# A recommendation tower on one core: the step's order rebuilt, index rows loaded once, and row gathers held until both interaction products are done

## The chip, the cores and the metric

The kernel runs on one core of one Trainium2 chip. The metric is device time in microseconds (us), lower is better. Before the change the median of 3 runs is 461.99 us (460.21 to 462.63).

## The reference, cut to what matters

There are 2048 samples. Each has a dense row of 128 numbers and 26 indices, one into each of 26 tables of 128-wide rows (the largest table has 125000 rows, others 12500, 1250 or 1000).

```python
e = stack([tbl_f[ids[:, f]] for f in range(26)], axis=1)      # (2048, 26, 128)
combined = concatenate([dense[:, None, :], e], axis=1)         # 27 features
inter = einsum('bnd,bmd->bnm', combined, combined)[:, I, J]    # 351 pairs per sample
h = concatenate([dense, inter, dense], axis=1)                 # 607
h = maximum(h @ W_top1 + b_top1, 0.0)                          # 512
h = maximum(h @ W_top2 + b_top2, 0.0)                          # 256
y = h @ W_top3                                                 # (2048, 1)
```

All is float32. The matrix products of the network and of the table look-up are done on halves split into a high and a low part, so that single-pass products keep the precision.

## The kernel before, in words

A tile is 128 samples; a step takes two of them, side 0 and side 1, so there are 8 steps. The 18 larger tables are "cold": their rows are gathered from memory by indirect transfers that GpSimd issues, one instruction for each table and tile, 36 in a step (`gather`, L312 to L320). The 8 smallest tables are "hot": they stay on the chip, and a look-up is a product of a table with a one-hot matrix that VectorE makes (`onehots`, L676) and TensorE multiplies (`hot_table`, L339 to L351, 132 products in a step). ScalarE copies their results to `featT` (`copy_hot`, L575).

For each tile TensorE transposes the dense row and the 18 gathered blocks in five groups of up to four (`transpose_group`, L357), through three accumulator banks `bankT` that ScalarE and VectorE empty (`copy_group`, L547 to L553). Then the interaction products, the gram: 128 small float32 products (`products`, L368 to L383), four of them, one for each 32 rows, side by side; each is recorded as two matmuls and two weight loads, so 512 of each in a step. VectorE transposes the gram (L693) and copies the useful pairs together (L699), TensorE transposes them (`transpose_pairs`), ScalarE and VectorE split them into high and low (L581, L707). The network follows: layer 1 (48 products), bias and relu on ScalarE (L588), split on VectorE (L714, L716), layer 2 (24 products), layer 3, and the result row.

Each engine has its own order, written out by hand. On TensorE step i begins with the transposes of side 0, then halves of the gram of side 0 lie between the blocks of layer 1 **of step i-1**; then the transposes of side 1, layer 2 of step i-1, quarters of the gram of side 1 between the first hot tables of step i+1, and the other hot tables. Step 0 and the last step are written out; steps 1 to 6 are a loop. In the last step layer 1 begins on side 0 while side 1 is not ready, in banks of its own.

GpSimd gathers for side s of step i+1 once the transposes of side s of step i are done (L330) and the index block of that side has come. SyncE's queue loads, in each step: the indices of the hot tables, one megabyte `ids_wide` (L262), after all one-hots of the step before; the index block of each side (L253) after that side's gathers have landed; and the dense rows (L258).

Of the kernel before, what the change touches and what calls it, by code (L numbers as in the profile page):

```python
# [4 lines left out]
P = 128  # L5
# [29 lines left out]
def dlrm_tower(nc, cold_ids, hot_ids, dense, cold, hot, w_dense, w_pairs, b1, w2, b2, w3, out):  # L35
# [60 lines left out]
    def on_scalar(q):  # L96


        return q % 2 == 0

    ctx = ExitStack()
    with ctx:
# [9 lines left out]
        idx = [sb(f"idx{s}", [P, NC - 1], int32) for s in range(SIDES)]  # L112
# [4 lines left out]
        pairs = sb("pairs", [P, PLACES])  # L117
# [21 lines left out]
        stages = sb("stages", [P, max(sum(widths), B)])  # L139
        y_row = stages[0:1, 0:B]  # L140
        places = [stages[:, 0:widths[0]], stages[:, widths[0]:sum(widths)], hid1_whole[:, :, :].rearrange("p m b -> p (m b)"),
# [3 lines left out]
        gram = ctx.enter_context(nc.psum_tensor("gram", [P, S, S], fp32))  # L145
        bankZ = pb("bankZ")
        bankH = [pb(f"bankH{k}") for k in range(2)]

        idx_loaded = [sem(f"idx_loaded{s}") for s in range(SIDES)]
        gathers_begun = sem("gathers_begun")  # L150
# [32 lines left out]
        last1_full = sem("last1_full")  # L183
        last1_whole = sem("last1_whole")
        last1_high = sem("last1_high")
        last1_ready = sem("last1_ready")
        last2_full = sem("last2_full")
        last2_ready = sem("last2_ready")
# [3 lines left out]
        ids_t = cold_ids.rearrange("(t p) f -> t p f", p=P)  # L192
# [38 lines left out]
        def last_hidden1_bank(m):  # L231

            return (*bankH, *bankT[1:])[m]

        def last_hidden1_at(m):
            return last_hidden1_bank(m)[:, 0:SB]

        def hidden2_at(m):
            return bankH[0][:, m * SB:(m + 1) * SB]

        def last_hidden2_at(m):
            return (bankH[0], bankZ)[m][:, 0:SB]
# [7 lines left out]
        def _(sp):  # L250
            def load_ids(i, side):
                t = i * SIDES + side
                sp.dma_start(idx[side][:, :], ids_t[bass.ds(t, 1), :, :].rearrange("a p f -> p (a f)"))\  # L253
                  .then_inc(idx_loaded[side], 16)

# [16 lines left out]
            load_ids(0, 0)  # L272
# [5 lines left out]
            load_whole(1)  # L278
            load_dense(0, 0)
            load_ids(0, 1)  # L280
# [5 lines left out]
            with sp.Fori(0, STEPS - 1) as i:  # L286

                sp.wait_ge(onehot_ready, (i + 1) * HOT)
                load_ids_wide(i + 1)
                for side in range(SIDES):  # L290

                    for q, group in enumerate(GROUPS):
                        gathered = len([slot for slot in group if slot])
                        sp.wait_ge(rows_loaded[side][q], i * (16 * gathered) + 16 * gathered)
                    load_ids(i + 1, side)

                    k, count = filled(i, side, 0)
                    sp.wait_ge(bankT_full[k], count)
                    load_dense(i + 1, side)
            sp.wait_ge(y_taken, STEPS + 1)  # L300
# [4 lines left out]
        def _(pool):  # L305
# [6 lines left out]
            def gather(i, side):  # L312
                for q, group in enumerate(GROUPS):
                    for slot in group:
                        if slot:
                            f = slot - 1
                            nc.gpsimd.indirect_dma_start(  # L317
                                rows[side][:, slot, :], None, cold[f][:, :],
                                bass.IndirectOffsetOnAxis(ap=idx[side][:, f:f + 1], axis=0),
                            ).then_inc(rows_loaded[side][q], 16)  # L320

            for side in range(SIDES):
                pool.wait_ge(idx_loaded[side], 16)
                gather(0, side)
            with pool.Fori(1, STEPS) as i:
                for side in range(SIDES):
                    pool.wait_ge(idx_loaded[side], i * 16 + 16)

                    k, count = filled(i - 1, side, len(GROUPS) - 1)
                    pool.wait_ge(bankT_full[k], count)  # L330

                    nc.gpsimd.sem_inc(gathers_begun, 1)
                    gather(i, side)

        @block.tensor
        def _(pe):
# [31 lines left out]
            def products(i, side, part):  # L368


                if part == 0:

                    upto = VISITS.index(("T", side, len(GROUPS) - 1))
                    for k in range(NT):
                        pe.wait_ge(bankT_free[k], i * per_step[k] + (before_loop[k] + BANK[:upto + 1].count(k)))
                x = featT[side]
                for g in range(part * S // 4, (part + 1) * S // 4):
                    for a in range(P // S):
                        at = (a * S + g) * N
                        last = nc.tensor.matmul(gram[a * S:(a + 1) * S, g, 0:N - 1], x[:, at:at + S],  # L380
                                                x[:, at + 1:at + N], start=True, stop=True)
                if part == 3:
                    last.then_inc(gram_full, 1)  # L383
# [15 lines left out]
            def layer1(i, m):  # L399
# [5 lines left out]
                if m == M1 // 2:  # L405
                    pe.wait_ge(y_taken, i + 1)
# [7 lines left out]

            EARLY = (0, 1)

            def last_bank_free(i, m):
                if m == 1:
                    pe.wait_ge(y_taken, i + 1)
                if m >= 2:  # L420

                    k = bankT.index(last_hidden1_bank(m))
                    pe.wait_ge(bankT_free[k], i * per_step[k] + (before_loop[k] + BANK[:SIDES * len(GROUPS)].count(k)))

            def layer1_early(i, m):

                pe.wait_ge(pairsT_ready, i * SIDES + 1)
                pe.wait_ge(denseT_ready, i * SIDES + SIDES)
                last_bank_free(i, m)
                o, w = last_hidden1_at(m), slice(m * P, (m + 1) * P)  # L430
                three_products(o, [wd[x][:, w] for x in range(2)], [denseT[x][:, :] for x in range(2)], True, False)
                for c in range(C):
                    three_products(o[:, 0:P], [wp[x][:, c, w] for x in range(2)],
                                   [pairsT[x][:, c, 0:P] for x in range(2)], False, False)

            def layer1_late(i, m):

                w = slice(m * P, (m + 1) * P)
                if m == 0:
                    pe.wait_ge(pairsT_ready, i * SIDES + SIDES)  # L440
                if m in EARLY:
                    at = slice(P, SB)
                else:
                    at = slice(0, SB)
                    last_bank_free(i, m)
                    three_products(last_hidden1_at(m), [wd[x][:, w] for x in range(2)],
                                   [denseT[x][:, :] for x in range(2)], True, False)
                for c in range(C):
                    last = three_products(last_hidden1_at(m)[:, at], [wp[x][:, c, w] for x in range(2)],
                                          [pairsT[x][:, c, at] for x in range(2)], False, c == C - 1)  # L450
                last.then_inc(last1_full, 1)
# [19 lines left out]
            def last_layer2():  # L471

                for c in range(M1):
                    pe.wait_ge(last1_ready, c + 1)
                    for m in range(M2):
                        last = three_products(last_hidden2_at(m), [w2s[x][:, c, m * P:(m + 1) * P] for x in range(2)],
                                              [hid1[x][:, c, :] for x in range(2)], c == 0, c == M1 - 1)
                        if c == M1 - 1:
                            last.then_inc(last2_full, 1)

            def last_layer3():
                for c in range(M2):
                    pe.wait_ge(last2_ready, c + 1)
                    last = nc.tensor.matmul(bankH[1][0:1, 0:SB], w3s[:, c:c + 1], hid2[:, c, :],
                                            start=c == 0, stop=c == M2 - 1)
                last.then_inc(bankH_full[1], 1)

            def step(i, first=False, last=False):


                def network(layer, *block):
                    if not first:
                        layer(i - 1, *block)

                for q in range(len(GROUPS)):
                    transpose_group(i, 0, q)

                for half in range(2):
                    network(layer1, 2 * half)
                    network(layer1, 2 * half + 1)  # L500
# [9 lines left out]
                if last:  # L510
# [8 lines left out]
                    for m in range(M1):  # L519
                        layer1_late(i, m)  # L520
# [311 lines left out]
```

## Time and profile before

| | us |
|---|---|
| median of 3 runs | 461.99 |
| span of the profiled execution (its own time is known by this span alone) | 721.1 |
| TensorE busy / weight loads | 370.9 / 335.2 |
| VectorE busy | 247.9 |
| GpSimd busy | 276.1 in 288 gathers |
| ScalarE busy | 145.0 |

The profiled execution is much longer than the timed ones. So a duration of one instruction can be read from it, but not every pause between two. "Issue" is time in which an engine waited for nothing that the profile shows; "remote" is a wait whose releaser is not seen. PE is TensorE, PEld its weight loads, DVE VectorE, ACT ScalarE, POOL GpSimd, SPq SyncE's queue.

### The profile page before, as it was taken

The numbers are of one execution on the slowest core, as the hardware profiler recorded it, in microseconds if no ns is written. First come the engines' busy times: TensorE is split into PE (matmuls) and PEld (weight loads), VectorE is DVE, ScalarE is ACT, GpSimd is POOL, SyncE is SP. The second block draws the span as 40 slices with busy tenths as digits, with TensorE's granted clock in tenths as the row PEclk, the third lists the DMA queues.
The fourth block names the chain that finished last, engine by engine and source line by source line (L and its number), as shares of the span: only waits on it lengthen the run. The fifth ranks groups of instructions, "written<-read, shape, count | busy, mean of one in ns | idle before, by whom it ended". The sixth has DMA issues, their size and how long they took to land.

```text
span 721.1 us, 14317 instructions
## 1 busy us (share of the span) xinstructions
PE 370.9 (51%) x6130; PEld 335.2 (46%) x6130; DVE 247.9 (34%) x788; ACT 145.0 (20%) x213; POOL 276.9 (38%) x295
## 2 busy tenths in 40 slices
PE   2054523294361994129730595308950198313997
PEld 1054412194351893029630495207950197303986
DVE  2364505073320537007440266104370072600742
ACT  1021502022030132002500043000430025100352
POOL 6470174501726007730277104770067400773000
PEclk9565755598565797559955698557975599655999
DMA  4545711103211021210212034220222104210000
GB/s 89 141 129 168 80 51 35 42 9 65 51 27 52 2 63 51 52 32 8 69 51 55 15 34 58 52 54 0 57 50 54 36 0 66 54 51 25 0 4 2
DMA packets 31484, 34.89 MB, mean 48 GB/s; under 512 B 7850, under 2 KB 26340, under 8 KB 31460
## 3 DMA queue, kind: packets, MB, share of 16 engines
q1 hardware_dynamic: 22244, 15.66, 11.6%
q0 software_dynamic: 9216, 18.89, 10.2%
q8 instruction: 18, 0.29, 0.2%
q14 instruction: 6, 0.04, 0.0%
HBM read 34.52 MB, written 0.01 MB: 48 GB/s over the span
## 4 chain that ended last, share of the span: by engine, by line
PE 37%; issue 35%; DMA 8%; another core or an unknown queue 8%; ACT 5%; SPq 3%; DVE 3%; ACTq 0%; DVEq 0%
PE bankT L349 16%; PE gram L380 10%; ACT featT L553 4%; DMA stages<-in_tbl 3%; SPq L270 3%; DMA square<-in_tbl 3%; PE bankH L395 3%; PE bankH L396 2%; PE bankH L397 2%; DMA ids_wide<-in_hot_ids 2%; PE bankT L365 2%; DVE onehot L676 2%; PE bankH L467 1%; SPq L276 1%
## 5 line engine op out<-in xcount | busy, mean ns | idle before, releaser
L317 POOL DMA_INDIRECT rows<-in_tbl,idx x288 | 276.1, 959 | 378.9 <-DMA idx<-in_cold_ids 234.1
L676 DVE TENSOR_SCALAR onehot<-ids_wide,row_no 125x256 fp32r<-125x256 int32 x528 | 150.6, 361 | 331.5 <-PE bankT L349 268.8
L380 PE MATMUL gram<-featT 128*32 128x26 f32 x4096 | 77.2, 204 | 234.8 <-issue 217.3
L380 PEld LDWEIGHTS gram<-featT 128*32 128x32 f32 x4096 | 61.2, 120 | 252.4 <-issue 246.1
L349 PE MATMUL bankT<-onehot,table_high 125*128 125x256 f32 x528 | 147.4, 313 | 50.7 <-DVE table_low L662 42.7
L349 PE MATMUL bankT<-onehot,table_low 125*128 125x256 f32 x528 | 142.5, 304 | 0.0
L349 PEld LDWEIGHTS bankT<-onehot,table_high 125*128 125x128 f32 x528 | 113.2, 214 | 55.6 <-DVE table_low L662 30.0
L349 PEld LDWEIGHTS bankT<-onehot,table_low 125*128 125x128 f32 x528 | 113.5, 215 | 0.0
L553 ACT COPY featT<-bankT 128x512 f32<-128x512 f32 (+1 forms) x64 | 67.2, 1164 | 71.8 <-remote 49.9
L365 PE MATMUL bankT<-ident,rows 128*128 128x128 f32 x304 | 48.5, 302 | 28.2 <-ACT featT L553 23.3
L575 ACT COPY featT<-bankT 128x256 f32<-128x256 f32 x64 | 38.4, 718 | 88.9 <-PE bankT L349 88.9
L365 PEld LDWEIGHTS bankT<-ident,rows 128*128 128x128 f32 x304 | 37.9, 155 | 34.5 <-issue 30.9
L395 PE MATMUL bankH<-hid_high,w_high 128*128 128x256 f32 x60 | 23.2, 386 | 34.1 <-DVE hid_low L716 34.1
L395 PEld LDWEIGHTS bankH<-hid_high,w_high 128*128 128x128 f32 x60 | 15.9, 265 | 35.2 <-DVE hid_low L716 35.2
L595 ACT ACTIVATE hid<-bankH,b2s 128x256 f32<-128x256 f32 x14 | 5.9, 471 | 129.1 <-remote 105.7
L553 DVE COPY featT<-bankT 128x512 f32<-128x512 f32 x16 | 19.1, 1194 | 35.6 <-PE bankT L365 35.6
L693 DVE STREAM_TRANSPOSE square<-gram 128x832 f32<-128x832 f32 x16 | 16.7, 1043 | 41.9 <-remote 23.5
L396 PE MATMUL bankH<-pairsT_low,wp_high 128*128 128x256 f32 (+1 forms) x96 | 27.7, 289 | 0.0
L395 PE MATMUL bankH<-pairsT_high,wp_high 128*128 128x256 f32 (+1 forms) x96 | 27.7, 289 | 0.0
L397 PE MATMUL bankH<-pairsT_high,wp_low 128*128 128x256 f32 (+1 forms) x96 | 27.7, 288 | 0.0
L601 ACT COPY stages<-bankH 1x256 f32 (+1 forms) x7 | 2.5, 362 | 117.4 <-PE bankH L467 117.4
L588 ACT ACTIVATE hid_whole<-bankH,b1s 128x256 f32<-128x256 f32 x28 | 11.8, 472 | 52.4 <-PE bankH L397 33.7
(76 smaller groups left out, 312.0 us busy)
## 6 DMA issues: line engine op xcount, KB each, us to landing
ids_wide<-in_hot_ids SPq DMA_DIRECT2D x7, 1024.0 KB
rows<-in_tbl,idx POOLq DMA_INDIRECT x288
stages<-in_tbl SPq DMA_DIRECT2D x3, 500.0 KB
rows<-in_dense SPq DMA_DIRECT2D x16, 64.0 KB, 11.6
hid_whole<-in_tbl SPq DMA_DIRECT2D x2, 500.0 KB
square<-in_tbl SPq DMA_DIRECT2D x2, 500.0 KB
ids_wide<-in_hot_ids SPq DMA_DIRECT2D x1, 896.0 KB
stages<-in_tbl SPq DMA_DIRECT2D x1, 625.0 KB
```

The lines of the kernel that those rows point to most:

```text
L270: sp.dma_start(view, source).then_inc(staged[place], 16)
L317: nc.gpsimd.indirect_dma_start(rows[side][:, slot, :], None, cold[f][:, :], bass.IndirectOffsetOnAxis(ap=idx[side][:, f:f + 1], axis=0),). ...
L349: last = nc.tensor.matmul(o, table[h][x][0:R, c, :], onehot[h % OH][0:R, c, :], start=c == x == 0, stop=c == CH[h] - 1 and x == 1)
L365: last = nc.tensor.transpose(bankT[k][:, n * P:(n + 1) * P], rows[side][:, slot, :], ident[:, :])
L380: last = nc.tensor.matmul(gram[a * S:(a + 1) * S, g, 0:N - 1], x[:, at:at + S], x[:, at + 1:at + N], start=True, stop=True)
L395: nc.tensor.matmul(o, weight[0], value[0], start=start, stop=False)
L396: nc.tensor.matmul(o, weight[0], value[1], start=False, stop=False)
L397: return nc.tensor.matmul(o, weight[1], value[0], start=False, stop=stop)
L553: copy(dst, src).then_inc(bankT_free[k], 1)
L575: last = nc.scalar.copy(by_sample(side)[:, :, first:first + len(lot)].rearrange("p b n -> p n b"), src[:, :, side, :])
L676: last = nc.vector.tensor_scalar(onehot[h % OH][0:R, c, :], ids_wide[0:R, h, :], row_no[0:R, c:c + 1], None, ALU.is_equal)
L693: nc.vector.transpose(square[:, :, :], gram[:, :, 0:N - 1].rearrange("p g j -> p j g"))\
```

## The change

- TensorE, step i: transposes of both sides, then the whole gram of side 0 and the whole gram of side 1, then both `transpose_pairs`, layer 1 of the **same** step, hot tables 0 and 1 of the next step, layer 2, hot tables 2 and 3, layer 3, hot tables 4 to 7. The loop covers steps 0 to 6; only the last is written out, in the same order without hot tables. The special last step (early layer 1, own banks) is gone.
- The gram of side 0 has accumulators of its own; that of side 1 uses the two banks of the network (`bankH`), and so waits for the result row of the step before.
- ScalarE and VectorE empty alternate groups on both sides (before, side 1 was ScalarE's alone).
- VectorE: copies, triangle 0, dense parts, triangle 1, both low parts of the pairs, one-hots of tables 0 to 2, split of layer 1, one-hots of tables 3 to 7.
- Indices of the cold tables are loaded once: tile 0, then tiles 1 to 15.
- GpSimd's gathers are written out for all steps, and all 36 of step i wait for both grams of step i-1.
- SyncE loads the dense rows first and then `ids_wide`.
- The last split of the dense weights moves ahead of step 0.

The core of the diff:

```diff
-            with pool.Fori(1, STEPS) as i:
-                for side in range(SIDES):
-                    pool.wait_ge(idx_loaded[side], i * 16 + 16)
-                    k, count = filled(i - 1, side, len(GROUPS) - 1)
-                    pool.wait_ge(bankT_full[k], count)
-                    nc.gpsimd.sem_inc(gathers_begun, 1)
-                    gather(i, side)
+            for i in range(STEPS):
+                for side in range(SIDES):
+                    if i == 0 and side == 0:
+                        pool.wait_ge(first_idx_loaded, 16)
+                    elif i == 0 and side == 1:
+                        pool.wait_ge(idx_loaded, 16)
+                    for q in range(len(GROUPS)):
+                        if i > 0 and side == 0 and q == 0:
+                            pool.wait_ge(gram_full, i * SIDES)
+                        gather_group(i, side, q)
```

```diff
+            def step(i, last=False):                      # TensorE
+                for side in range(SIDES):
+                    for q in range(len(GROUPS)):
+                        transpose_group(i, side, q)
+                for side in range(SIDES):
+                    products(i, side)
+                for side in range(SIDES):
+                    transpose_pairs(i, side)
+                for m in range(M1):
+                    layer1(i, m)
+                if not last:
+                    hot_rows(i, 0)
+                for m in range(M2):
+                    layer2(i, m)
+                if not last:
+                    hot_rows(i, 1)
+                layer3(i)
+                if not last:
+                    for m in range(2, len(LOTS)):
+                        hot_rows(i, m)
```

```diff
+                triangle(i, 0)                            # VectorE
                 for side in range(SIDES):
                     dense_parts_of(i, side)
-                pairs_low(i, 0)
-                if first:
-                    make(*range(1, OH))
-
-                make(OH)
                 triangle(i, 1)
-                make(*range(OH + 1, HOT))
-                pairs_low(i, 1)
+                for side in range(SIDES):
+                    pairs_low(i, side)
+                if not last:
+                    for h in range(OH):
+                        onehots(i, h)
+                split_hidden1(i)
+                if not last:
+                    for h in range(OH, HOT):
+                        onehots(i, h)
```

`triangle(i, 1)` now also waits for the first `transpose_pairs` of the step, and `products(i, 1)` for the result row of step i-1.

## Rows read from the trace of the kernel before

**Rows 1.** The page's chain of waits, share of the span by engine.
```profile
PE 37%; issue 35%; DMA 8%; another core or an unknown queue 8%; ACT 5%; SPq 3%; DVE 3%; ACTq 0%; DVEq 0%
```

**Rows 2.** Waits: who waited for whom, total us, times, longest us.
```profile
PE gram L380 <- issue: 217.3, 146, 8.3
```

**Rows 3.** Timeline of a gather phase: start us, us, engine, line, operation, count, [idle before].
```profile
457.94 0.53 PE L380 MATMUL gram<-featT 128*32 128x26 f32 x20 [3.11 <-ACT featT L553]
482.77 0.84 ACT L595 ACTIVATE hid<-bankH,b2s 128x256 f32<-128x256 f32 x2 [25.07 <-remote]
491.16 1.49 PE L380 MATMUL gram<-featT 128*32 128x26 f32 x91 [0.45 <-issue]
```

**Rows 4.** Timeline of TensorE: starts of steps 0, 4, 5 and 7, and layer 2's wait.
```profile
77.99 1.27 PE L365 MATMUL bankT<-ident,rows 128*128 128x128 f32 x8
427.26 1.04 PE L365 MATMUL bankT<-ident,rows 128*128 128x128 f32 x8
448.45 0.58 PE L395 MATMUL bankH<-hid_high,w_high 128*128 128x256 f32 x1 [6.86 <-DVE hid_low L716]
512.39 1.04 PE L365 MATMUL bankT<-ident,rows 128*128 128x128 f32 x8
683.18 1.04 PE L365 MATMUL bankT<-ident,rows 128*128 128x128 f32 x8
```

**Rows 5.** The page's group of the gathers: busy us, mean ns, idle before.
```profile
L317 POOL DMA_INDIRECT rows<-in_tbl,idx x288 | 276.1, 959 | 378.9 <-DMA idx<-in_cold_ids 234.1
```

**Rows 6.** Timeline of GpSimd: first and last of the 36 gathers of one step.
```profile
440.41 1.03 POOL L317 DMA_INDIRECT rows<-in_tbl,idx  x1 [39.93 <-DMA idx<-in_cold_ids]
...
484.52 0.95 POOL L317 DMA_INDIRECT rows<-in_tbl,idx  x1 [0.30 <-issue]
```

**Rows 7.** Windows after that last gather: busy time and count of PE, PEld, DVE, ACT, POOL, then PEclk, DMA share, GB/s.
```profile
485.70:487.00 1.30, 0.00 (x0) 0.13 (x1) 0.00 (x0) 0.00 (x0) 0.00 (x0) 0.50 0.19 50
487.00:488.00 1.00, 0.20 (x1) 0.00 (x0) 0.00 (x0) 0.00 (x0) 0.00 (x0) 0.50 0.00 0
```

**Rows 8.** Timeline: transposes of a short group, half a gram, copies on ScalarE.
```profile
452.05 0.85 PE L365 MATMUL bankT<-ident,rows 128*128 128x128 f32 x3
433.45 1.29 PE L380 MATMUL gram<-featT 128*32 128x26 f32 x128
684.33 3.34 ACT L553 COPY featT<-bankT 128x512 f32<-128x512 f32 x3
```

**Rows 9.** Timeline of TensorE: grams in written-out code, with no layer between them.
```profile
82.58 1.81 PE L380 MATMUL gram<-featT 128*32 128x26 f32 x193 [1.05 <-ACT featT L553]
88.12 0.57 PE L380 MATMUL gram<-featT 128*32 128x26 f32 x44 [3.74 <-issue]
...
701.17 1.49 PE L380 MATMUL gram<-featT 128*32 128x26 f32 x152
704.76 1.05 PE L380 MATMUL gram<-featT 128*32 128x26 f32 x102 [2.10 <-issue]
```

**Rows 10.** Timeline: the dense weights' first sum, and small operations of the last step.
```profile
82.22 0.69 DVE L722 TENSOR_TENSOR hid_whole<-hid_whole 128x512 f32<-128x512 f32 x1
689.56 0.84 ACT L588 ACTIVATE hid_whole<-bankH,b1s 128x256 f32<-128x256 f32 x2 [1.89 <-PE bankH L397]
705.89 1.05 DVE L693 STREAM_TRANSPOSE square<-gram 128x832 f32<-128x832 f32 x1 [5.02 <-PE gram L380]
709.07 0.56 DVE L707 TENSOR_TENSOR pairsT_low<-bankZ,pairsT_high 128x384 fp32r<-128x384 f32 x1 [1.26 <-ACT pairsT_high L581]
719.31 0.29 SPq L301 DMA_DIRECT2D out_y<-stages  x1
```

**Rows 11.** The chain in order of time: start us, us, products of the look-up.
```profile
504.87 7.69 PE bankT L349 x64
```

**Rows 12.** Timeline: the load of `ids_wide`, and the one-hots that wait for it.
```profile
424.10 0.38 SPq L262 DMA_DIRECT2D ids_wide<-in_hot_ids  x1
439.48 7.85 DVE L676 TENSOR_SCALAR onehot<-ids_wide,row_no 125x256 fp32r<-125x256 int32 x26 [7.87 <-DMA ids_wide<-in_hot_ids]
```

More of the change, by code:

```diff
@@ L366, in transpose_group, with products @@
                 last.then_inc(bankT_full[k], 1)
[L368 to L375, printed above, removed]
+            def products(i, side):
+                upto = VISITS.index(("T", side, len(GROUPS) - 1))
+                for k in range(NT):
+                    pe.wait_ge(bankT_free[k], i * per_step[k] + (before_loop[k] + BANK[:upto + 1].count(k)))
+                if side:
+                    pe.wait_ge(y_taken, i + 1)
                 x = featT[side]
-                for g in range(part * S // 4, (part + 1) * S // 4):
+                for g in range(S):
                     for a in range(P // S):
                         at = (a * S + g) * N
-                        last = nc.tensor.matmul(gram[a * S:(a + 1) * S, g, 0:N - 1], x[:, at:at + S],
+                        last = nc.tensor.matmul(gram[side][a * S:(a + 1) * S, g, 0:N - 1], x[:, at:at + S],
                                                 x[:, at + 1:at + N], start=True, stop=True)
-                if part == 3:
-                    last.then_inc(gram_full, 1)
+                last.then_inc(gram_full, 1)
             def transpose_pairs(i, side):
@@ L539, in _ @@
                 hot_rows(-1, m)
-            step(0, first=True)
             pe.wait_ge(split_ready, WHOLES)
             pe.wait_ge(small_loaded, 3 * 16)
-            with pe.Fori(1, STEPS - 1) as i:
+            with pe.Fori(0, STEPS - 1) as i:
                 step(i)
@@ L691, in triangle @@
                 dve.wait_ge(gram_full, i * SIDES + (side + 1))
-                nc.vector.transpose(square[:, :, :], gram[:, :, 0:N - 1].rearrange("p g j -> p j g"))\
+                if side:
+                    dve.wait_ge(bankZ_full, i * SIDES + side)
+                nc.vector.transpose(square[:, :, :], gram[side][:, :, 0:N - 1].rearrange("p g j -> p j g"))\
                   .then_inc(square_ready, 1)
@@ L724, in dense_weights_low, with step @@
                 low(WHOLES - 1)
-            def step(i, first=False, last=False):
-                def make(*which):
-                    if not last:
-                        for h in which:
-                            onehots(i, h)
-                for q in range(len(GROUPS)):
-                    if not on_scalar(q):
-                        copy_group(i, dve, nc.vector.tensor_copy, 0, q)
-                if first:
-                    dense_weights_low()
-                    make(0)
-                else:
-                    make(*range(OH))
-                    split_hidden1(i - 1)
+            def step(i, last=False):
+                for side in range(SIDES):
+                    for q in range(len(GROUPS)):
+                        if not on_scalar(side, q):
+                            copy_group(i, dve, nc.vector.tensor_copy, side, q)
                 triangle(i, 0)
@@ L744, in step @@
                     dense_parts_of(i, side)
-                pairs_low(i, 0)
-                if first:
-                    make(*range(1, OH))
-                make(OH)
                 triangle(i, 1)
-                make(*range(OH + 1, HOT))
-                pairs_low(i, 1)
+                for side in range(SIDES):
+                    pairs_low(i, side)
+                if not last:
+                    for h in range(OH):
+                        onehots(i, h)
+                split_hidden1(i)
+                if not last:
+                    for h in range(OH, HOT):
+                        onehots(i, h)
             for side in range(SIDES):
@@ L813 @@
     arrays = {
-        "cold_ids": ids[:, cold], "hot_ids": ids[:, hot].T, "dense": dense,
+        "cold_ids": ids[:, cold].reshape(-1, P, len(cold)).transpose(1, 0, 2), "hot_ids": ids[:, hot].T, "dense": dense,
         **{f"tbl_{f}": tables[f] for f in range(N_TABLES)},
```

216 lines of the change are left out of this document (40 added, 176 removed).

## The prediction, made before the changed kernel was run

> **What bounds the kernel now.** I read the page's chain first. Of the 721.1 us span 35%, 252 us, is "issue" [rows 1], and the waits put 217.3 us of such idle time before the small products of the gram [rows 2]. The timed runs take 462 us, so 259 us of this execution are not in them. 721.1 - 252 = 469 us, within 2% of the median: the issue time is nearly all that the two differ by.
>
> The timeline of step 4 shows where it lies. GpSimd gathers from 440.41 to 485.47 [rows 6]. In that stretch the gram runs 20 products at once from 457.94, and the next 17 take until 491.16, when the other 91 of the half go in 1.49 us [rows 3]. ScalarE sees the end of layer 2 only after 25.07 us, with an unseen releaser [rows 3]. Small products and their signals stand still while gathers run. I take this as a matter of the recorded execution: if it were in the timed runs, they would take 720 us.
>
> A step without it is found from clean pieces. Steps 4 and 5 begin 85.1 us apart [rows 4]. The half gram of 457.94 to 492.6 takes 34.7 us and would take 1.3 [rows 3, 8]; the recorded step less 33.4 is 51.7 us, and about 1 us of late signal ahead of it goes too: 50.7 us. The whole: 78.0 us until step 0 begins, 7 x 50.7 = 355, and 37.9 us from the last step's start to the end of the span [rows 4], together 471 us. The timed runs want (462 - 78 - 37.9) / 7 = 49.4 us for a step. So pauses removed, the trace explains the median to 2%, and I carry times to the timed runs without a factor.
>
> What bounds those 50 us is TensorE's order: it waits 6.86 us for the split of layer 1 [rows 4], because VectorE first makes 26 one-hot blocks whose indices come late [rows 12]. GpSimd is close behind. Its 36 gathers take 45.06 us (1.25 us each, 0.95 and a gap of 0.30) [rows 6]; the page's mean of 959 ns agrees [rows 5]. They start for step i+1 during step i, so they are hidden by work of TensorE, with 4 to 5 us to spare. GpSimd's idle 234.1 us for the index blocks [rows 5] are mostly that lengthened step and cost nothing.
>
> **The change part by part.** The part that decides is GpSimd's wait. Before, gathers of a step lie beside transposes, grams, network and look-up. Now all 36 start after both grams of the step before, and the next grams need the last of them. So a ring closes, and its length is the step, if nothing else is longer:
> - from gram done to the first gather: 0.2 us, a signal (hops of that kind are 0.1 to 0.2).
> - 36 gathers: 45.1 us [rows 6].
> - the last one landing: traffic is 50 GB/s up to 487.0 and 0 after it, 1.5 us behind the end of the instruction [rows 7]; with the signal 2.0.
> - three transposes of the last group: 0.85 us at half clock (rows 7 show the clock at 0.50 in such a quiet stretch) [rows 8].
> - the copy of that group: three 512-wide copies take 3.34 us [rows 8], 1.1 each, so the narrower one 0.95, and two signals 0.2.
> - both grams, 512 recorded products. 128 take 1.29 us at full clock [rows 8]: 0.18 for the last and 8.7 ns between two. 91 take 1.49 us at the half clock [rows 3]: 14.4 ns. The engine has waited for rows before it, so I take half clock: 7.3 us; at full clock 4.5.
>
> Sum: 0.2 + 45.1 + 2.0 + 0.85 + 1.15 + 7.3 = 56.6 us. That is 7.2 us more than the 49.4 of now.
>
> Everything else of a step lies beside the gathers, if it fits. From the end of the grams: pairs of side 0 transposed, triangle 1 (1.05 + 0.9, [rows 10]), pairs_low of side 0 queued behind it (0.56), pairs transpose, high and low part of side 1: 5.1 us in which TensorE is idle; now nothing of another step fills it. Layer 1 then, 48 products at 0.12 us each (64 take 7.69) [rows 11], 5.8 us. VectorE has to make 24 to 26 one-hot blocks before the split of layer 1, 7.9 us [rows 12], so the split (2.3 us) ends at 15.3; layer 2 (2.9 us) at 18; the other five tables are 40 to 42 blocks, 12 us, to 27; the last table's products to 29. All but the last group's transposes to 36. The gathers and their landing take 47.3. So 11 us of spare time cover the longer serial network, the added waits of `triangle(i, 1)` and of `products(i, 1)`, and the clock being half for part of it; if the cover is gone, each further microsecond is a microsecond of the step.
>
> The indices loaded once remove two small loads per step and the wait for them. Hidden before (5 us to spare), hidden now: nothing. `ids_wide` is loaded after the dense rows of side 1 are freed, which is the transpose of side 1's first group, about 36 us behind the grams. From issue at 424.10 to the one-hots at 439.48 it took 15.4 us [rows 12], so it lands at about 52, and is wanted at 56.6 + 5: hidden, 10 us to spare. The 6.86 us wait that TensorE has now [rows 4] goes, but behind the gathers it is worth nothing. Copies split over two engines: the ten groups take some 6 us instead of 9, all but one beside gathers: nothing, save in step 0.
>
> The ends: step 0 begins at 78.0 now [rows 4]. The sum and split of the dense weights moves ahead: three operations like the 0.69 us one [rows 10], 2.3 us with signals. Ten groups of transposes and copies: 7 us. The grams have no rows before them in a first pass. In written-out code 193 products ran and then the engine stood 3.74 us, in the last step 152 and then 2.10 [rows 9]. For 512 in a row I take 4.5 + 2 x 3.74 = 12 us (bounds 4.5 and 4.5 + 3 x 3.74 = 15.7). First grams done: 78.0 + 2.3 + 7 + 12 = 99.3. Last step, written out too: two pauses of 2.1, 4.2 us. The end behind the last gram: 5.1 to layer 1, 5.8 for it, ScalarE 0.84 [rows 10], split 1.1, the rest of layer 2 2.2, 0.84, layer 3 1.0, copy 0.4, and 1.8 from the output's issue to the end of the span [rows 10]: 19.3; with some of it at half clock 21.
>
> Sum: 99.3 + 7 x 56.6 + 4.2 + 21 = 520.7 us. The same reckoning was 9 us too long for the kernel before, and part of that lies in the beginning and end, so I say 516.
>
> **A rule weighed.** Inside the loop the gram's 128 products ran without a pause [rows 8], so in the sum steps 1 to 6 have none. The Trainium skill (Runtime: NRT & Kernel Launch, Instruction fetch mechanics) says that instructions come in blocks of 256, fetched ahead in order, and that a jump out of the fetched window stalls. By it each step would stand in a gram of 1024 instructions as in rows 9, by the trace of the loop it does not; but before, no 512 products stood in a row there, so it is a rival below. The Trainium skill (SBUF — State Buffer, Who interferes with whom) says that VectorE's two-port operations shut GpSimd out. Here 26 one-hot blocks lie across the first gathers of rows 6, which stay at 0.95 to 1.1 us: the trace does not show it, and the sum has nothing for it.
>
> **The rivals.**
> - Cheap gathers, the other side. If the 0.30 us gaps belong to the recorded execution as the pauses do, 36 gathers are 34.2 us and the ring is 45.7 us, above the 43 of TensorE's own chain (29 + 7 + 7). Then 99.3 + 7 x 45.7 + 25.2 = 444 us. It decides from (462 - 124.5) / 7 = 48.2 us, which is a gather each 1.02 us. For it: one recorded execution, known to be lengthened. Against: the gap is the same 0.30 in the very first gathers, with TensorE idle.
> - Starved grams. The pause of rows 9 comes for each quarter of 512 products in every step: two or three pauses of 2.1 to 3.74 us, 4 to 11 us a step, less what half clock gives back: 516 + 7 x 6.5 = 561 us (545 to 590). For it: both places with grams in a row have it. Against: both are written-out code.
> - Gathers dearer than recorded, or slowed by company. The kernel before bounds them: 36 in at most 49.4 us, 1.37 each; the step is then 60.9 and the time 546.
> - The pauses beside gathers are real. Then the chain of the rest would wait for the gathers' end in each step, above 85 us. The median of 462 speaks against it; I give it nothing.
> - No difference would need the wait not to bind, or a ring of 48.2; it is the edge of the first rival.
>
> **How the numbers follow.** Ring as summed, 495 to 545 us: 0.62. Starved grams, 545 to 590: 0.17. Dearer gathers, 530 to 555: 0.10. Cheap gathers, 430 to 480: 0.11, of which faster 0.07, within 0.5% 0.01, and slower by a little 0.03. (0.5%, 2.3 us, is what a measurement can tell here.) Faster 0.07, same 0.01, slower 0.92; for what I have not thought of I take 0.08, 0.03, 0.89. Range 484 to 568: it leaves out most of the cheap gathers and the upper half of the starved grams.
>
> **What would show it.** GpSimd's first gather of each step is released by TensorE's gram, the other 35 follow at 1.25 us, and the transposes of the last group wait for the transfer of the rows. The gram's products run without pauses in the loop, since no gather runs beside them; so the recorded span comes much nearer the timed median than now, unless signals of the network are held up as ScalarE's was. Waits of VectorE for `ids_wide` vanish. The forecast is wrong if steps are under 49 us in the timed runs, which only a gather pace near 1.0 us allows, or if transposes of both sides are not over when the last rows land.

## The result: slower, 555.5 us for 461.1

The changed kernel takes 555.5 us (554.82 to 556.43) against 461.1 us in the same session; the ratio is 1.204, 95% interval 1.199 to 1.209. The forecast was 516 us, range 484 to 568. One recorded execution took 556.4 us with a span of 554.6, so 1.8 us lie around the span.

First the chain of waits of the changed kernel, share of the span by engine and by line. Of before, [rows 1] answer to the first line.

```profile
POOL 39%; DMA 24%; issue 17%; PE 15%; DVE 2%; ACT 2%; SPq 1%; POOLq 0%; DVEq 0%; ACTq 0%
POOL rows L290 39%; DMA rows<-in_tbl,idx 14%; DMA stages<-in_tbl 7%; PE gram L350 5%; PE bankH L350 4%; PE bankT L336 3%; DMA square<-in_tbl 3%; SPq L255 1%; PE bankH L364 1%; ACT table_high L451 1%; PE bankH L365 1%; PE bankH L366 1%; DVE table_low L529 0%; DVE wp_low L529 0%; PE bankZ L359 0%
```

The gathers are the chain now: 39% on GpSimd and most of "issue" are the 0.30 us gaps between gathers, and 14% are gathered rows on their way. TensorE is left with 15%.

Then GpSimd's timeline: the first gather of steps 1 to 5 (columns as in [rows 6]).

```profile
107.75 0.94 POOL L290 DMA_INDIRECT rows<-in_tbl,idx  x1 [51.51 <-PE bankH L350]
170.24 0.94 POOL L290 DMA_INDIRECT rows<-in_tbl,idx  x1 [17.54 <-PE bankH L350]
231.50 0.95 POOL L290 DMA_INDIRECT rows<-in_tbl,idx  x1 [16.48 <-PE bankH L350]
292.49 1.00 POOL L290 DMA_INDIRECT rows<-in_tbl,idx  x1 [16.08 <-PE bankH L350]
351.96 0.94 POOL L290 DMA_INDIRECT rows<-in_tbl,idx  x1 [14.56 <-PE bankH L350]
```

Each is released by the gram of side 1 (now in `bankH`). The steps are 62.5, 61.3, 61.0 and 59.5 us long, and GpSimd stands idle 14.6 to 17.5 us in each, where the forecast had 11.5. Here is one such pause, TensorE and the others together: the last gather, then the transposes that wait for its rows, both grams, and the next first gather is at 351.96 above.

```profile
336.45 0.94 POOL L290 DMA_INDIRECT rows<-in_tbl,idx  x1 [0.30 <-issue]
344.50 1.76 PE L336 MATMUL bankT<-ident,rows 128*128 128x128 f32 x7 [13.28 <-DMA rows<-in_tbl,idx]
346.18 3.01 PE L350 MATMUL gram<-featT 128*32 128x26 f32 x256
346.29 0.93 DVE L438 COPY featT<-bankT 128x384 f32<-128x384 f32 x1 [13.87 <-PE bankT L336]
349.33 2.35 PE L350 MATMUL bankH<-featT 128*32 128x26 f32 x256
```

The last gather's instruction ends at 337.39, and TensorE gets its rows at 344.50, 7.1 us later. In the window between (columns as in [rows 7]) the transfer engines are half busy at 127 GB/s, and nothing else on the core works:

```profile
337.39:344.40 7.01, 0.00 (x0) 0.00 (x0) 0.00 (x0) 0.00 (x0) 0.00 (x1) 0.50 0.53 127
```

SyncE's timeline shows what is moved there. The load of `ids_wide`, one megabyte, is issued 8 us ahead of the last gather's end; the profile's page gives such a load 14.8 us to landing, which makes 344.0.

```profile
329.19 0.38 SPq L241 DMA_DIRECT2D ids_wide<-in_hot_ids  x1
```

In the first step the same load goes out at 82.29, and the first gram, begun at 83.86, stands still for 13 us (TensorE's timeline, beside [rows 9]):

```profile
83.86 1.62 PE L350 MATMUL gram<-featT 128*32 128x26 f32 x169
98.45 1.39 PE L350 MATMUL gram<-featT 128*32 128x26 f32 x87 [12.97 <-issue]
```

The view of the transfers points to what the engine stood for. It lists packets, megabytes and share of each queue, and one queue, q8, is of the kind `instruction`. From 86 to 96 us, while the megabyte moves, q8 brings nothing. From 96 to 97 it brings one packet, and the gram goes on at 98.45:

```profile
q1 hardware_dynamic: 55, 0.05, 13.6%
q8 instruction: 1, 0.02, 5.5%
```

### The profile page after: what moved, and what is told of

Its sections match the earlier page's. It is cut to its first block, busy times and chain, and to the rows that moved or that the text cites. A ratio compares the mean times of both kernels' runs of the same rounds, so it can differ in the third digit from the quotient of the medians.

```text
span 554.6 us, 14167 instructions
## 1 busy us (share of the span) xinstructions
PE 344.5 (62%) x6112; PEld 316.8 (57%) x6112; DVE 286.3 (52%) x808; ACT 123.5 (22%) x189; POOL 276.3 (50%) x295
## 4 chain that ended last, share of the span: by engine, by line
POOL 39%; DMA 24%; issue 17%; PE 15%; DVE 2%; ACT 2%; SPq 1%; POOLq 0%; DVEq 0%; ACTq 0%
POOL rows L290 39%; DMA rows<-in_tbl,idx 14%; DMA stages<-in_tbl 7%; PE gram L350 5%; PE bankH L350 4%; PE bankT L336 3%; DMA square<-in_tbl 3%; SPq L255 1%; PE bankH L364 1%; ACT table_high L451 1%; PE bankH L365 1%; PE bankH L366 1%; DVE table_low L529 0%; DVE wp_low L529 0%; PE bankZ L359 0%
## 5 line engine op out<-in xcount | busy, mean ns | idle before, releaser
L320 PEld LDWEIGHTS bankT<-onehot,table_high 125*128 125x128 f32 x528 | 106.9, 203 | 50.7 <-DVE table_low L529 29.0
L438 DVE COPY featT<-bankT 128x512 f32<-128x512 f32 (+1 forms) x40 | 44.3, 1128 | 140.1 <-PE bankT L336 139.9
L438 ACT COPY featT<-bankT 128x512 f32<-128x512 f32 (+1 forms) x40 | 44.7, 1153 | 104.7 <-PE bankT L336 104.3
L350 PE MATMUL gram<-featT 128*32 128x26 f32 x2048 | 27.8, 226 | 14.1 <-issue 14.1
L350 PEld LDWEIGHTS gram<-featT 128*32 128x32 f32 x2048 | 26.6, 148 | 16.8 <-issue 16.8
L364 PE MATMUL bankH<-pairsT_high,wp_high 128*128 128x256 f32 x96 | 32.6, 339 | 0.0
L365 PE MATMUL bankH<-pairsT_low,wp_high 128*128 128x256 f32 x96 | 32.5, 338 | 0.0
L366 PE MATMUL bankH<-pairsT_high,wp_low 128*128 128x256 f32 x96 | 32.2, 336 | 0.0
L350 PE MATMUL bankH<-featT 128*32 128x26 f32 x2048 | 22.5, 204 | 7.1 <-issue 6.7
L350 PEld LDWEIGHTS bankH<-featT 128*32 128x32 f32 x2048 | 21.2, 121 | 8.3 <-issue 8.0
L364 PEld LDWEIGHTS bankH<-pairsT_high,wp_high 128*128 128x128 f32 x96 | 24.4, 254 | 0.0
## 6 DMA issues: line engine op xcount, KB each, us to landing
ids_wide<-in_hot_ids SPq DMA_DIRECT2D x7, 1024.0 KB, 14.8
```

What stands on the lines that cost most here:

```text
L320: last = nc.tensor.matmul(o, table[h][x][0:R, c, :], onehot[h % OH][0:R, c, :], start=c == x == 0, stop=c == CH[h] - 1 and x == 1)
L350: last = nc.tensor.matmul(gram[side][a * S:(a + 1) * S, g, 0:N - 1], x[:, at:at + S], x[:, at + 1:at + N], start=True, stop=True)
L364: nc.tensor.matmul(o, weight[0], value[0], start=start, stop=False)
L365: nc.tensor.matmul(o, weight[0], value[1], start=False, stop=False)
L366: return nc.tensor.matmul(o, weight[1], value[0], start=False, stop=stop)
L438: copy(dst, src).then_inc(bankT_free[k], 1)
```

## The experiments

Times are medians; "before" beside them is the kernel before in the same session, 458.5 to 459.5 us.

**The load of ids_wide ahead of the dense rows.**

```diff
 with sp.Fori(0, STEPS - 1) as i:
+    sp.wait_ge(onehot_ready, (i + 1) * HOT)
+    load_ids_wide(i + 1)
     for side in range(SIDES):
         ...                      # the wait for the first transposes, unchanged
         load_dense(i + 1, side)
-    sp.wait_ge(onehot_ready, (i + 1) * HOT)
-    load_ids_wide(i + 1)
```

> The changed kernel, with SyncE's load of ids_wide put ahead of the two dense loads of the step, so that it is issued when the one-hots of the step before are done, some 29 us behind the grams, and not 37. Theory (collision): the last gathers of a step land 7.0 us behind their instruction because one megabyte of ids_wide is on the same transfer engines (issued at 329.19, traffic until 344.4). Landed 8 us earlier, it is out of the way when the 36th gather is issued; landing falls from 7.0 to about 2 us, the step from 60.2 to 55 us, and the pause of 12.97 us in the first gram shrinks too: 555.5 - 7 x 5 - 8 = 512 us (505 to 525). Rival (gathers land slowly by themselves, 36 in a row fill their queue): 555 us, the landing still 7 us.

508.6 us (507.9 to 509.1), 46.9 us less than the changed kernel and inside the range expected. The steps are 54.6 us in the mean. TensorE's timeline of step 3 and of the first step, and GpSimd's next first gather:

```profile
251.17 3.50 PE L335 MATMUL bankT<-ident,rows 128*128 128x128 f32 x15 [8.89 <-DMA rows<-in_tbl,idx]
254.60 2.78 PE L349 MATMUL gram<-featT 128*32 128x26 f32 x256
260.17 0.94 POOL L289 DMA_INDIRECT rows<-in_tbl,idx  x1 [9.65 <-PE bankH L349]
...
87.53 0.94 PE L349 MATMUL gram<-featT 128*32 128x26 f32 x87 [2.00 <-issue]
```

GpSimd's pause fell from 14.6 to 17.5 us to 9.65, and the pause of the first gram from 12.97 to 2.00. The last gather's instruction ended at 250.52, so its rows came 0.65 us behind it and not 7.1. Collision holds, gathers that land slowly by themselves do not. But 15 transposes, almost all of side 1, are still pending at 251.17: earlier gathers were held up too, only the last ones no longer.

**The transfer priced by itself.**

```diff
-sp.dma_start(ids_wide[:, :, :], hot_ids[:, bass.ds(i * SB, SB)].partition_broadcast(P))
+sp.dma_start(ids_wide[:, 0:1, :], hot_ids[0:1, bass.ds(i * SB, SB)].partition_broadcast(P))
```

> The changed kernel, with the load of ids_wide in the loop cut to one table's indices, 128 KB for 1 MB (the one-hots of the other seven tables are then those of step 0). It prices the transfer by itself. Collision theory: landing about 2 us in each step, no long pause in the first gram, 505 to 515 us. Rival (gathers land slowly by themselves): 555 us. If the first gram still pauses for 13 us, the pause is fetching of instructions alone and not the transfer.

501.8 us (500.6 to 502.9), 3 below the range expected. This kernel leaves out most of the hot indices of later steps, so its results are not those of the reference; it is there to price the transfer. TensorE's timeline of step 3: now only the last group is pending when its rows land.

```profile
249.87 0.90 PE L336 MATMUL bankT<-ident,rows 128*128 128x128 f32 x3 [2.75 <-DMA rows<-in_tbl,idx]
```

So the large load costs 54 us of the 555.5, and the early place saves 47 of them. The steps are 53.7 us in the mean, for 60.9. What is left, 502 us, is the ring without the collision.

**GpSimd's wait alone put back.**

```diff
-if i > 0 and side == 0 and q == 0:
-    pool.wait_ge(gram_full, i * SIDES)
+if i > 0 and q == 0:
+    k, count = filled(i - 1, side, len(GROUPS) - 1)
+    pool.wait_ge(bankT_full[k], count)
```

> The changed kernel with GpSimd's wait alone put back: the gathers of a side start when the transposes of that side in the step before are done. Theory (the ring bounds the change): gathers lie beside grams again, the step falls from 60.2 to between 45.1 (36 gathers) and 50 us, the time to 555.5 - 7 x 10 to 15 = 450 to 485 us. Rival (TensorE's new serial order is what costs): under 10 us a step... it would stay above 520 us. The recorded span should be far above the timed runs again, since small products run beside gathers; if it isn't, the pauses of the kernel before come from something else.

470.6 us (468.4 to 471.7), ratio to before 1.024 (1.022 to 1.027), as the theory expected. One wait is 85 of the 94 us. The span recorded was 469.9, so the last sentence of the expectation missed: small products beside gathers do not stall a recording. GpSimd's timeline, two steps:

```profile
239.70 0.94 POOL L290 DMA_INDIRECT rows<-in_tbl,idx  x1 [2.80 <-PE bankT L337]
287.37 0.94 POOL L290 DMA_INDIRECT rows<-in_tbl,idx  x1 [2.84 <-PE bankT L337]
```

A step is 47.67 us, with 2.8 idle: TensorE's own chain, as all transposes follow the last table's products without a wait for rows.

**The same wait added to the kernel before.**

```diff
 pool.wait_ge(bankT_full[k], count)
+if side == 0:
+    pool.wait_ge(gram_full, i * SIDES)
```

> The kernel before, with one wait added: the gathers of side 0 of a step also wait for both grams of the step before. Theory (ring): 45.1 us of gathers, landing 2 us, last group's transposes and copy 2 us, rest of layer 2, the gram of side 1 with the first hot tables between its quarters 6 to 8 us: 56 to 58 us a step for 49.4, so 461 + 7 x 7.5 = 514 us (500 to 530). ids_wide is issued early there, so no collision. Rival (the wait is free where TensorE bounds the step): 461 to 470 us.

497.2 us (496.8 to 501.6), 38 more than before and 3 below the range expected. GpSimd's timeline:

```profile
210.08 1.00 POOL L317 DMA_INDIRECT rows<-in_tbl,idx  x1 [9.25 <-PE gram L382]
264.24 1.01 POOL L317 DMA_INDIRECT rows<-in_tbl,idx  x1 [9.07 <-PE gram L382]
```

Steps of 54.2 us here, 45.1 of gathers and 9.1 between. The ring costs 38 us in the old order. In the new order it costs 44 with the small `ids_wide` on both sides (501.8 against 458.3, the run with own release and small load below), and 85 in the changed kernel, because the late load lies on it.

**The kernel before, recorded once more.**

> The kernel before, unchanged, recorded once more. The recorded execution had a span of 721.1 us against 462 timed; the changed kernel and four others were recorded at their timed time. If the pauses of the small products beside gathers are a matter of recording that kernel, this span is again far above 470 us. If they were a matter of that one execution, the span is about 459 us, and the step of 49.4 us that I derived can be read directly: then TensorE should wait some 7 us in it for the split of layer 1.

459.8 us with a span of 458.0, one execution. The 721.1 us belonged to that one execution. GpSimd's and TensorE's timelines here: two first gathers 50.5 us apart, as derived, and layer 2's wait of [rows 4]:

```profile
183.86 1.00 POOL L317 DMA_INDIRECT rows<-in_tbl,idx  x1 [7.19 <-DMA idx<-in_cold_ids]
234.40 1.00 POOL L317 DMA_INDIRECT rows<-in_tbl,idx  x1 [5.55 <-DMA idx<-in_cold_ids]
...
242.40 0.58 PE L395 MATMUL bankH<-hid_high,w_high 128*128 128x256 f32 x1 [6.23 <-DVE hid_low L716]
```

**Both: the wait put back and ids_wide early.** The edits of the first and third experiment together.

> The changed kernel with GpSimd's wait put back to the transposes of its own side, and ids_wide loaded ahead of the dense rows. With the first alone the step was 47.65 us and 470.6 us in all; GpSimd had 2.7 us idle in a step. Theory (TensorE's own serial chain now bounds, ids_wide only touches the first pass): the step stays 47.6, the pause of about 11 us in the first gram goes: 458 to 464 us. Rival (ids_wide still delays the one-hots in each step): the step falls to 45.3 (gathers alone), 443 to 450 us.

480.4 us (478.8 to 481.8), 10 slower than with the wait alone: both expectations missed. The pause of the first gram went, but GpSimd's idle time alternates. Its timeline, SyncE's load just ahead of the first of these rows, and TensorE's wait behind it:

```profile
181.35 0.94 POOL L289 DMA_INDIRECT rows<-in_tbl,idx  x1 [3.05 <-PE bankT L336]
236.07 0.94 POOL L289 DMA_INDIRECT rows<-in_tbl,idx  x1 [9.77 <-PE bankT L336]
283.78 0.95 POOL L289 DMA_INDIRECT rows<-in_tbl,idx  x1 [2.98 <-PE bankT L336]
...
174.83 0.38 SPq L241 DMA_DIRECT2D ids_wide<-in_hot_ids  x1
...
190.79 0.90 PE L336 MATMUL bankT<-ident,rows 128*128 128x128 f32 x3 [6.96 <-DMA rows<-in_tbl,idx]
```

`ids_wide` goes out at 174.83, while the last gathers of side 1 are being issued (the last ends at 178.3), and TensorE gets those rows at 190.79, 12 us behind. The next load goes out at 229.21, 2.9 us behind the last gather of its step, which ended at 226.30, and that step is 47.7 us again; the one after at 277.32, 3.5 us ahead of the last gather's end, and the step is 55.0. So the alternation goes with whether the load starts before or behind the last gathers. Without the ring "early" is the bad place; in the late place, behind the transposes of side 1, only rows that nobody waits for yet are in flight. A small load in the early place was not run.

**VectorE's split ahead of the one-hots, in the kernel before.**

```diff
-make(*range(OH))
-split_hidden1(i - 1)
+split_hidden1(i - 1)
+make(*range(OH))
```

> The kernel before with one exchange on VectorE: the split of layer 1 ahead of the one-hots of tables 0 to 2 and not behind them. Reading of the kernel before: TensorE waits 6.9 us in each step for that split, because the one-hots wait for ids_wide. If that wait is on the path of the timed runs, 459 us falls by 7 x 3 to 4 us, until the 45.1 us of gathers bound the step: 430 to 442 us. Rival (gathers or their index loads already bound the step): 455 to 460 us.

462.1 us (460.3 to 465.2), 0.7% slower than before (0.3 to 1.0%); the theory, 430 to 442 us, failed, and the rival's 455 to 460 is the nearer. The wait changed its name. TensorE's wait in the second recording of before, then in this kernel (waits: total us, times, longest):

```profile
PE bankH L395 <- DVE hid_low L716: 32.0, 5, 7.1
```

```profile
PE bankZ L390 <- DVE pairs L699: 35.8, 6, 7.3
```

The triangle still stands behind the one-hots and these behind `ids_wide`.

**The same with the cold indices loaded once** (index loads and written-out gathers as in the changed kernel, each side released by its own transposes).

> As the run before it, and the cold indices loaded once, as in the changed kernel; gathers wait only for the transposes of their side. It prices the third part of the change apart from the wait. If index loads hold GpSimd up once TensorE's wait is gone, this is faster than the exchange alone by up to 5 us; if they are hidden, the two agree to 2 us. Floor of both by gathers: 78 + 7 x 45.1 + 38 = 432 us.

459.1 us (455.9 to 466.5), ratio to before 1.001 (0.997 to 1.005). That is 3 us less than with the exchange alone, more than the 2 us that would have meant hidden index loads.

**The indices loaded once, alone.** As the last, with VectorE's old order.

> The kernel before with the cold indices loaded once and the gathers written out, released by the transposes of their side; VectorE's order is the old one. GpSimd stands idle 4 to 7 us in each step of the kernel before, put down to the index load, which is queued behind ids_wide. Theory (TensorE's chain of some 50 us bounds, the gathers follow it): no difference, 456 to 461 us. Rival (the late index load is on the path): 459 - 7 x 4 = 431 us.

454.4 us (451.8 to 455.9), ratio to before 0.991 (0.987 to 0.995): a small gain, where no difference was expected (456 to 461 us), and far from the rival's 431. It is the part of the change that is worth keeping.

**That kernel with a small ids_wide.** The edit of the second experiment.

> As the run before it, with ids_wide in the loop cut to one table's indices, 128 KB for 1 MB (the other seven tables' one-hots are those of step 0). In the old order VectorE waits up to 10 us in a step for ids_wide, and TensorE 7 us for the split behind it. If that is on the path, the step falls from 50.5 to the 45.1 us of the gathers plus a little: 425 to 440 us. Rival (another wait takes its place, as when the split was put first): 452 to 460 us.

417.7 us (416.7 to 419.7), below the 425 to 440 expected and below my floor of 432 (the results are again not those of the reference). The floor counted 38 us from the last step's start, while behind the last gather only some 24 are left. GpSimd never waits after 75.63, so gathers bound this kernel: 252 of them in 315 us, and 24 us behind the last.

**The changed kernel, own release, small ids_wide.**

> The changed kernel with gathers released by the transposes of their side, and ids_wide in the loop cut to 128 KB (other one-hots as in step 0). With the full load it took 470.6 us at 47.65 us a step; loaded earlier it took 480.4, every second step 7 us longer because the rows of the last group landed late. Theory: there too the transfer collides with the last gathers, and without it the step is TensorE's chain of 47.6 us, and the long pause of the first gram is gone: 455 to 461 us. Rival (the 480 has another cause, two releases out of step): 470 to 480 us again.

458.3 us (456.9 to 460.4), as expected. Steps of 48 us: TensorE's serial chain bounds the new order even with no big transfer. The old order with the same small load takes 417.7, so the new order, without the ring and without the large load, is 41 us dearer.

**The version that beats both.** The indices loaded once, and what the network waits for ahead of the one-hots on VectorE.

```diff
-make(*range(OH))                 # in all steps but the first
 split_hidden1(i - 1)
 triangle(i, 0)
 for side in range(SIDES):
     dense_parts_of(i, side)
+if not first:
+    make(*range(OH))
 pairs_low(i, 0)
```

> The kernel before with the cold indices loaded once (454.4 us so far), and VectorE's order changed so that what the network waits for comes ahead of the one-hots, which wait for ids_wide: copies, split of layer 1, triangle 0, dense parts, one-hots of tables 0 to 2, low part of the pairs. With ids_wide cut to 128 KB the same kernel took 417.7 us, with GpSimd never waiting: so the full load costs 37 us through whoever waits for it. Theory (it costs through VectorE's queue, where split and triangle stand behind the one-hots): TensorE's waits of 7 us for the split and of 5 to 8 for the pairs both go, 425 to 440 us. Rival (the one-hots themselves are needed at once, TensorE waits at the first hot table instead): 448 to 456 us.

425.9 us (422.3 to 427.1), ratio to before 0.922 (0.913 to 0.932), as expected. GpSimd's last long waits in the whole execution, and VectorE's timeline of a step:

```profile
75.89 0.94 POOL L304 DMA_INDIRECT rows<-in_tbl,idx  x1 [20.80 <-PE bankT L351]
169.05 0.94 POOL L304 DMA_INDIRECT rows<-in_tbl,idx  x1 [2.92 <-PE bankT L351]
```

```profile
219.16 0.74 DVE L702 TENSOR_TENSOR hid_low<-hid_whole,hid_high 128x512 fp32r<-128x512 f32 x1
219.94 1.05 DVE L679 STREAM_TRANSPOSE square<-gram 128x832 f32<-128x832 f32 x1
...
223.19 7.97 DVE L662 TENSOR_SCALAR onehot<-ids_wide,row_no 125x256 fp32r<-125x256 int32 x26
```

The transfer, issued at 204.71, is as large as before. Its traffic has ended by 222.8, just ahead of the first one-hot that needs it at 223.19, and the gathers, without a wait of a microsecond after 169.05, are the bound.

One thing in this recording stands in no other. A single gather instruction took 8.17 us, where those before and behind it took 0.95. It began 0.4 us behind a run of 32 one-hots on VectorE and ended 0.1 us behind it:

```profile
320.39 8.48 DVE L662 TENSOR_SCALAR onehot<-ids_wide,row_no 125x256 fp32r<-125x256 int32 x32
320.82 8.17 POOL L304 DMA_INDIRECT rows<-in_tbl,idx  x1 [0.30 <-issue]
```

That is what the second rule weighed in the prediction would look like, where a VectorE operation shuts GpSimd out. It is one gather of 288; why only this one is open.

## Why the prediction was right, and where its sizes were off

**The ring.** The central step held: the wait closes a ring of gathers, landing, transposes and grams. Put back, it returns 85 us; added to the old order, it costs 38. Direction and mechanism are shown, and the signs foretold came: each first gather is released by the gram, the others follow at 1.25 us, the last transposes wait for rows, and the recorded span agrees with the timed runs. One sign of being wrong came too: 7 transposes and not 3 were left when the last rows landed. The number 516 came out 39.5 us low, and the terms of the sum show where:

| term | forecast | one step (292.49 to 351.96) |
|---|---|---|
| signal and 36 gathers | 45.3 | 44.9 |
| landing | 2.0 | 7.1 |
| transposes behind it | 0.85 | 1.7 |
| copy ahead of the grams | 1.15 | 0: it lies beside the gram of side 0 |
| both grams | 7.3 | 5.5 |
| signal | | 0.3 |
| sum | 56.6 | 59.5 |

Over steps 1 to 6 the mean is 60.9 us (107.75 to 473.19), 4.3 more than forecast, 26 us in six. The first grams were done at 107.5 and not 99.3, another 8.2 us; they took 23.6 us, beyond the bound of 15.7. The rest, last ring and end, agree within 2 us. The 5 us that I took off at the end by the reckoning of before were wrong in sign.

Part of the agreement is luck. The sum without any collision was 520.7 us, and the kernel without it takes 501.8: the grams were priced at half clock throughout, where the granted clock was 0.71 and 1.00 of full in the two grams above, and the copy was put on the path, where it lies beside a gram. A step was forecast 2.9 us too long in all. So 19 us too many hid part of the 54 that were missing. And 555.5 lies outside the 495 to 545 of the ring as summed; the stated range reached it only by the rivals.

**The failing step** is the sentence on `ids_wide`: "it lands at about 52, and is wanted at 56.6 + 5: hidden". It landed at 51.8, as foretold. I asked only who waits for it, and not what else is in flight while it moves: the last gathers, on which the ring hangs. That is the landing (7.1 us for 2.0) and, through a pause of 12.97 us for 3.74, the first grams. Both runs with the load moved or cut confirm it. The landing of [rows 7] was read where no such load was on its way.

**The reading of before.** The pauses taken out gave 50.7 us a step; the second recording has 50.5, and the wait of 6.2 us for the split. The cause named, recording small products beside gathers, is not right: nine other recordings with gathers beside products (the second of before and eight of the experiments) agree with their timed runs. What that one execution met is open. "Behind the gathers it is worth nothing" held for the changed kernel. That GpSimd is close behind held: it waits 4.0 to 7.2 us a step in that recording, for 4 to 5.

**Indices loaded once: nothing.** Nearly: in the old order, alone, it is worth 0.9%. In the changed kernel it was not priced by itself.

**The rivals.** Cheap gathers: none, the gap of 0.30 us is in every recording that agrees with its timed run. The rival's number was off too, because TensorE's own chain in the new order is 47.7 us, not 43; where the 4.7 us lie I have not taken apart. Starved grams: not in the loop (256 products in 3.01 and in 2.35 us above). That its range held 555.5 is chance. In the first pass such pauses came, as the sum itself had them, and one was far above its 3.74 us. Dearer gathers: no, 1.25 us each throughout; but slower landing by company is what came, and I had put it under that name without its cause. The Trainium skill (Runtime: NRT & Kernel Launch, Instruction fetch mechanics) says that a sequencer fetches its next block of instructions through a DMA queue of its own. The first gram agrees: its pause was 12.97 us beside the megabyte and 2.00 without it, and the packet on q8 came just before it ended.

**What the new order costs by itself**: with the full load 470.6 against 459, 12 us, of which most is the pause in the first gram, 11.5 us here (458.3 with the small load). That it is so little is the load's doing as well: in the old order the load is on the path, and with the small load the old order takes 417.7 and the new one 458.3.

## What to carry to other kernels

When a transfer is called hidden, ask two questions: when its reader wants it, and which other transfers are in flight beside it and who waits for those. A wait that turns a two-sided pipeline into a ring adds everything between the last item and the release to each step, however small the interference that it was to avoid. And when an engine waits behind another's queue, moving one instruction may only rename the wait, as it did here; the gain of 8%, with the indices loaded once, came when all that the next engine needed stood ahead of the one batch that depends on the late load.

## What the runs showed of the hardware

Gathers do slow the small products, but little. Windows on the second recording of before, halves of a gram at full clock: the first, third and fourth beside two gathers, the second with none (columns as in [rows 7]):

```profile
225.75:227.55 1.80, 1.73 (x130) 1.49 (x129) 0.00 (x0) 0.84 (x2) 1.50 (x2) 1.00 0.96 71
230.56:231.85 1.29, 1.29 (x130) 1.25 (x130) 0.00 (x0) 0.84 (x2) 0.00 (x0) 1.00 1.01 100
247.68:249.52 1.84, 1.75 (x130) 1.51 (x129) 0.00 (x0) 0.84 (x2) 1.43 (x2) 1.00 0.22 60
251.55:253.40 1.85, 1.74 (x130) 1.50 (x129) 1.74 (x6) 0.00 (x0) 1.31 (x2) 1.00 0.14 42
```

128 products take 1.80 to 1.85 us beside gathers and 1.29 us with none. The transfer engines are busiest where the products are fast, and hardly busy in the last row, so it goes with the gathers and not with the load on the transfer engines; by what way is not shown. With all 512 beside gathers that is 2.5 us a step: the two grams last 8.0 us, from 242.78 to 250.81, with GpSimd's wait put back, and 5.5 in the changed kernel, although part of these ran at a lower clock. The ring buys these 2.5 us for 6 to 13: 53.7 us (small load) to 60.9 us a step, against 47.7.

In the new order, written-out grams in a row pause 1.1 to 2.4 us for each 128 products or so, and much longer where the large load is on its way: 12.97 us in the changed kernel, 11.50 with GpSimd's wait put back. The kernel before has such a pause too, 9.7 us in its second recording; in the old order with the indices loaded once the longest is 9.2 us with the full load and 2.0 with the small one. The same code in later passes of the loop does not pause, and there q8 is silent: from 170 to 500 us of the changed kernel's recording it has no packet.
